# Order of the exchange transfers and size of the weight transfers in a cross-attention stage

### What is the reference?

```python
def _L0_xattn_ref(q, k, v):            # q: (4, 512, 512), k = v = ctx_512: (4, 512, 128)
    H, KV = 32, 8                      # 32 query heads, 8 key heads, head size 16
    D = E // H
    G = H // KV
    qh = q.reshape(B, S, KV, G, D).transpose(0, 2, 3, 1, 4)
    kh = k.reshape(B, S, KV, D).transpose(0, 2, 1, 3)
    vh = v.reshape(B, S, KV, D).transpose(0, 2, 1, 3)
    scores = jnp.einsum('bkgsd,bktd->bkgst', qh, kh) / scale
    weights = jax.nn.softmax(scores, axis=-1)
    out = jnp.einsum('bkgst,bktd->bkgsd', weights, vh)
    ...
# x = layernorm(x + out) follows; and for each of w_gate, w_up, w_down (2048 x 512 values):
def weight_quant(w):
    scale = 1.0 / jnp.clip(jnp.mean(jnp.abs(w)), EPS)
    wq = jnp.clip(jnp.round(w * scale), -1.0, 1.0) / scale
```

### Which lines change?

On SyncE, at a batch's change, the wait for the x exchange and the reads that need it (the next batch's keys and the queries of three groups ahead) are put behind the maxima's row of the next group. On GpSimd the weights' first fetches go in halves, each when its half has been summed; the second fetches go in quarters, spread between the operations on the chunk before; and each cut chunk is stored in halves. The amounts moved and computed are the same.

```diff
@@ -614,7 +614,8 @@
         shifted = sem("shifted")
         norm = sem("norm")
         added, moments, applied = sem("added"), sem("moments"), sem("applied")
-        raw_in = [sem("raw_in0"), sem("raw_in1")]
+        raw_in = [[sem(f"raw_in{i}{half}") for half in range(2)] for i in range(2)]
+        quarter_in = [sem("quarter_in0"), sem("quarter_in1")]
         sized, folded, sum_out, sum_in, cut_made = sem("sized"), sem("folded"), sem("sum_out"), sem("sum_in"), sem("cut_made")
         compared, ter_made = sem("compared"), sem("ter_made")
         ter_out = [sem("ter_out0"), sem("ter_out1")]
@@ -663,7 +664,6 @@
                 sp.dma_start(XP[b % 2][0], XTH[:].bitcast(F32)).then_inc(x_out, 16)
                 sp.wait_ge(m_free, drained("xt", (b, 1)))
                 sp.dma_start(XP[b % 2][1], XTL[:].bitcast(F32)).then_inc(x_out, 16)
-                sp.wait_ge(x_out, 32 * (b + 1))
 
             def stack_queries(g):
                 b, j = g // KV, g % KV
@@ -693,6 +693,7 @@
             sp.wait_ge(ctx_lo, 1)
             sp.dma_start(CP[1], CL[:].bitcast(F32)).then_inc(ctx_out, 16)
             unload_x(0)
+            sp.wait_ge(x_out, 32)
             sp.wait_ge(ctx_out, 32)
             sp.wait_ge(ones_set, 4)
             stack_keys(0, 0, 4)
@@ -705,15 +706,19 @@
                 b, j = g // KV, g % KV
                 if g >= 1:
                     sp.wait_ge(t_full, STEPS_S * g)
-                if j == 5 and b + 1 < NB:
+                exchange = j == 5 and b + 1 < NB
+                if exchange:
                     unload_x(b + 1)
-                    stack_keys(b + 1, 0, 4)
-                if g + 3 < GROUPS:
+                elif g + 3 < GROUPS:
                     stack_queries(g + 3)
                 if j == 0 and b >= 1:
                     stack_keys(b, 4, 8)
                 if g + 1 < GROUPS:
                     shift_row(g + 1)
+                if exchange:
+                    sp.wait_ge(x_out, 32 * (b + 2))
+                    stack_keys(b + 1, 0, 4)
+                    stack_queries(g + 3)
 
         @block.gpsimd
         def _(pool):
@@ -725,11 +730,19 @@
             pool.wait_ge(ones_set, 3)
             pool.memset(V[:, :, :, :, HD], 1.0).then_inc(ones_set, 1)
 
-            def fetch(c):
-                dst = WRAW[c % 2][:]
+            def fetch_quarters(c, lo, hi, arrived):
+                dst = WRAW[c % 2][:, D * lo:D * hi]
                 if c % 12 >= 8:
-                    dst = dst.rearrange("p (c n) -> p c n", c=4)
-                pool.dma_start(dst, FW["chunks"][c % 12]).then_inc(raw_in[c % 2], 16)
+                    pool.dma_start(dst.rearrange("p (c n) -> p c n", n=D), FW["chunks"][c % 12][:, lo:hi, :]).then_inc(arrived, 16)
+                else:
+                    pool.dma_start(dst, FW["chunks"][c % 12][:, D * lo:D * hi]).then_inc(arrived, 16)
+
+            def fetch_half(c, half):
+                fetch_quarters(c, 2 * half, 2 * half + 2, raw_in[c % 2][half])
+
+            def fetch_quarter(c, i):
+                if 14 <= c < 24:
+                    fetch_quarters(c, i, i + 1, quarter_in[c % 2])
 
             folds = 0
 
@@ -744,11 +757,13 @@
                 pool.wait_ge(folded, folds)
 
             def sum_weights():
-                fetch(0)
-                fetch(1)
+                for c in range(2):
+                    for half in range(2):
+                        fetch_half(c, half)
                 for c in range(12):
-                    pool.wait_ge(sized, 2 * c + 2)
-                    fetch(c + 2)
+                    for half in range(2):
+                        pool.wait_ge(sized, 2 * c + half + 1)
+                        fetch_half(c + 2, half)
                 fold(wpart[:].rearrange("p q w -> p w q"), 8)
                 pool.dma_start(FW["sums"], wpart[:, 0, :]).then_inc(sum_out, 16)
                 pool.wait_ge(sum_out, 16)
@@ -765,17 +780,24 @@
                 for c in chunks:
                     w, q = c // 4, c % 4
                     raw, ter, below = WRAW[c % 2][:], WTER[:, 0, c % 2, :], WTER[:, 1, c % 2, :]
-                    pool.wait_ge(raw_in[c % 2], 16 * (c // 2 + 7))
-                    if c >= 2:
-                        pool.wait_ge(ter_out[c % 2], 16 * (c // 2))
+                    if c < 2:
+                        for half in range(2):
+                            pool.wait_ge(raw_in[c % 2][half], 16 * 7)
+                    else:
+                        pool.wait_ge(quarter_in[c % 2], 64 * (c // 2))
+                        pool.wait_ge(ter_out[c % 2], 32 * (c // 2))
                     gp.tensor_scalar(ter, raw, cut[:, 0, w:w + 1], None, ALU.is_gt).then_inc(compared, 1)
+                    fetch_quarter(c + 13, 2)
                     gp.tensor_scalar(below, raw, cut[:, 1, w:w + 1], None, ALU.is_lt).then_inc(compared, 1)
                     pool.wait_ge(compared, 2 * c + 2)
-                    if c + 2 < 12:
-                        fetch(c + 14)
+                    fetch_quarter(c + 13, 3)
+                    fetch_quarter(c + 14, 0)
                     gp.tensor_tensor(ter, below, ter, ALU.subtract).then_inc(ter_made, 1)
                     pool.wait_ge(ter_made, c + 1)
-                    pool.dma_start(FW["scratch"][w][:, q, :], ter).then_inc(ter_out[c % 2], 16)
+                    fetch_quarter(c + 14, 1)
+                    for half in range(2):
+                        cols = slice(WCH // 2 * half, WCH // 2 * (half + 1))
+                        pool.dma_start(FW["scratch"][w][:, q, cols], ter[:, cols]).then_inc(ter_out[c % 2], 16)
 
             sum_weights()
             for b in range(NB - 1):
@@ -787,7 +809,7 @@
                     gp.tensor_scalar(X[:, b, i, :], Z[b % 2][:, i, :], ln["mean"][:, i:i + 1], ln["rstd"][:, i:i + 1],
                                      ALU.subtract, ALU.mult).then_inc(applied, 1)
             for written in ter_out:
-                pool.wait_ge(written, 16 * 6)
+                pool.wait_ge(written, 32 * 6)
 
         @block.scalar
         def _(act):
@@ -826,7 +848,7 @@
                         piece = 4 * g + s // 4
                         c, half = piece // 2, piece % 2
                         raw = WRAW[c % 2][:, WCH // 2 * half:WCH // 2 * (half + 1)]
-                        act.wait_ge(raw_in[c % 2], 16 * (c // 2 + 1))
+                        act.wait_ge(raw_in[c % 2][half], 16 * (c // 2 + 1))
                         ac.activation(raw, raw, ACT.Abs,
                                       accum_out=wpart[:, 2 * (c % 4) + half, c // 4:c // 4 + 1]).then_inc(sized, 1)
                 elif x[0] == "O":
```

### What does the profiler show before the change?

How to read it: one execution, slowest core, us unless ns; L and a number is a source line. 1 busy time by engine, 2 the same in 40 slices (tenths; PEclk the granted TensorE clock), 3 DMA queues, 4 the chain that set the end, 5 groups by cost and what they waited for, 6 DMA issues and landing times. The chain is left out here.

```text
span 2812.7 us, 34294 instructions
## 1 busy us (share of the span) xinstructions
PE 2066.3 (73%) x12308; PEld 1398.0 (50%) x12308; DVE 1822.6 (65%) x2851; ACT 1217.9 (43%) x2168; POOL 801.8 (29%) x712
## 2 busy tenths in 40 slices
PE   5999997386877886899847999994014589677760
PEld 4778775122222223555526777772003477555540
DVE  3456555476767757899963555654885433788876
ACT  2332222285556563677762322321862021556540
POOL 1211322106577511121111212131000130666654
PEclk8999998589889888999967999997555599999995
DMA  4422221655244204000013223221002000899965
GB/s 142 98 56 59 57 58 23 180 173 144 90 127 121 61 12 170 1 1 1 1 38 98 64 50 69 52 62 60 0 0 107 1 1 0 308 307 303 305 223 164
DMA packets 84875, 266.48 MB, mean 95 GB/s; under 512 B 17488, under 2 KB 19024, under 8 KB 73600
## 3 DMA queue, kind: packets, MB, share of 16 engines
q0 software_dynamic: 29856, 153.33, 18.2%
q1 hardware_dynamic: 53856, 111.01, 13.9%
q10 hardware_dynamic: 1024, 0.26, 0.0%
HBM read 171.70 MB, written 41.99 MB: 76 GB/s over the span
## 5 line engine op out<-in xcount | busy, mean ns | idle before, releaser
L875 DVE TENSOR_REDUCE x_negm<-x_M 128x2 f32<-128x1024 f32 x256 | 309.3, 1223 | 115.4 <-PE x_M L935 114.9
L824 ACT ACTIVATE x_PT<-x_T 128x512 f32<-128x512 f32 x512 | 280.2, 598 | 210.8 <-PE x_T L955 206.0
L317 ACT ACTIVATE L_attn_PT<-L_attn_T 128x512 f32<-128x512 f32 x320 | 175.4, 595 | 357.9 <-PE L_attn_T L519 357.7
L387 DVE TENSOR_REDUCE L_attn_negm<-L_attn_M 128x2 f32<-128x1024 f32 (+1 forms) x192 | 191.8, 1041 | 56.5 <-PE L_attn_M L500 56.2
L224 POOL DMA_DIRECT2D L_attn_QKS<-L_attn_HL x64 | 34.9, 546 | 598.0 <-ACT L_attn_HL L302 564.3
L955 PE MATMUL x_T<-x_QS,x_KS 49*128 49x512 f32 x512 | 144.0, 559 | 64.0 <-ACT x_PT L824 43.7
L517 PE MATMUL L_attn_T<-L_attn_QKS 97*128 97x256 f32 (+3 forms) x512 | 164.6, 383 | 10.2 <-DMA L_attn_QKS<-L_attn_mT 7.9
L964 PE MATMUL x_O<-x_PT,x_V 128*32 128x512 f32 x1024 | 160.7, 704 | 7.6 <-issue 7.6
L955 PEld LDWEIGHTS x_T<-x_QS,x_KS 49*128 49x128 f32 x512 | 53.0, 204 | 217.5 <-ACT x_PT L824 135.9
L935 PE MATMUL x_M<-x_KS,x_QS 48*128 48x512 f32 x512 | 120.7, 468 | 42.8 <-DMA x_QS<-x_xl 23.3
L498 PE MATMUL L_attn_M<-L_attn_QKS 96*128 96x384 f32 (+2 forms) x384 | 134.8, 420 | 19.2 <-DVE L_attn_XTL L361 11.5
(11 more groups left out here) (377 smaller groups left out, 5711.9 us busy)
## 6 DMA issues: line engine op xcount, KB each, us to landing
L_attn_QKS<-L_attn_HL SPq DMA_DIRECT2D x192, 128.0 KB, 4.7
L_attn_QKS<-L_attn_HL POOLq DMA_DIRECT2D x192, 128.0 KB, 4.1
moe_y_rows<-slots_YS SPq DMA_DIRECT2D x48, 256.0 KB, 7.6
x_WRAW<-in_w_gateT POOLq DMA_DIRECT2D x8, 1024.0 KB, 7.5
x_QS<-x_xh SPq DMA_DIRECT2D x128, 64.0 KB, 2.4
x_WRAW<-in_w_upT POOLq DMA_DIRECT2D x8, 1024.0 KB, 5.6
x_WRAW<-in_w_downT POOLq DMA_DIRECT2D x8, 1024.0 KB, 5.9
ffn_w<-x_WTER POOLq DMA_DIRECT2D x12, 512.0 KB, 3.6
```

The lines of the kernel that those rows point to most:

```text
L317: ac.activation(PT[:, s, bank], T[:, bank], ACT.Exp, scale=SCALE).then_inc(t_free, 1)
L387: last = ve.tensor_reduce(negm[:, g % 2, h0:h0 + nh, i], src, AX.X, ALU.max, negate=True)
L824: ac.activation(PT[:, s // 4, head(s), :], T[(STEPS_S * g + s) % 3][:], ACT.Exp, scale=SCALE).then_inc(t_free, 1)
L875: ve.tensor_reduce(negm[:, g % 2, u // 4:4:2, u % 4], m[:].rearrange("p (r k) -> p r k", r=2), AX.X, ALU.max, negate=True).then_inc(m_free, 1)
```

### What were the times without the change?

| | before |
|---|---|
| time, median of 3 runs | 2813.01 us (2809.75 to 2814.63) |
| time of the profiled execution | 2814.64 us |
| its span | 2812.7 us |
| TensorE matmul busy | 2066.3 us (73%) |
| VectorE busy | 1822.6 us (65%) |
| ScalarE busy | 1217.9 us (43%) |
| GpSimd busy | 801.8 us (29%) |
| granted TensorE clock, mean | 0.858 |

### What was expected?

GpSimd's path to the residual addition was taken to bound the kernel, the exchanges' 20 us worth nothing. Issues 22 us, less 2 (sums' store), plus 2 (clock), less 3 (overlap): 19 us, 2813 to 2832 us, range 2820 to 2840.

### What happened to the run time?

Run time went up by 0.74%.

The changed kernel takes 2826.83 us (median of 14 runs, 2816.41 to 2841.16), the kernel before 2805.86 us in 14 runs (2797.29 to 2814.71): a ratio of 1.0074, 95% interval 1.0056 to 1.0092. It is 21 us slower. The first three runs of before, shown ahead of the prediction, lie at the upper end of its 14.

The account below looks back on a forecast made before the run.

Parts of the forecast that it names:

- That VectorE's moments wait for GpSimd behind each exchange, and that GpSimd has no slack ahead of it: Some 45 to 55 us after each exchange, VectorE waits 5.32, 1.05 and 2.12 us for GpSimd's residual addition; GpSimd hardly idles.
- The sum of the issues: GpSimd's added fetches and stores, 0.56 us each: 3.3, 10.8 and about 8 us in batches 0 to 2, 22 us together.
- That they could overlap: GpSimd's issues between the two comparisons might overlap them; 3 us taken off the sum in case.
- The small terms: Weight sums' small store may land 2 us sooner; TensorE longer at the lower clock in batches 1 and 2, about 2 us.
- whatever TensorE gains at the exchange it only waits longer here: At the residual addition behind each exchange, TensorE waits behind VectorE, so the exchanges' 20 us are worth nothing.
- a few microseconds: Half a group after the exchange, this much may come back because the next batch's keys and queries are issued later.
- The strongest way to the other side: GpSimd's smaller issues mostly hidden, sums land several microseconds earlier, part of the exchange's 20 us kept: 2803 us; faster 0.07.

### Why was the prediction right, and where a step of it was not?

**The main cause of the measured outcome**, 21 us slower (ratio 1.0074): GpSimd issues the weights' second fetches in quarters and the stores in halves, each issue holds the engine for 0.54 to 0.62 us, and they stand ahead of the addition of the residual, for which VectorE's layernorm moments, and behind them TensorE, already waited. From a batch's first cut to its addition GpSimd took 33.57, 84.07 and 82.98 us and now takes 36.86, 94.88 and 91.55 us, 22.7 us more; VectorE's three waits for it grew from 8.5 to 32.9 us. The smaller transfers alone, with SyncE's order as before, gave the same ratio, 1.0074 (1.0049 to 1.0100); the new order alone gave 0.9993 (0.9974 to 1.0012). With the smaller transfers kept and one chunk of each batch moved behind the addition the ratio was 0.9975 (0.9951 to 0.9999), while the same move with whole transfers gave 1.0002: the issues cost time only as long as the addition behind them is waited for.

**That VectorE's moments wait for GpSimd behind each exchange, and that GpSimd has no slack ahead of it**: right; before, the waits were 5.32, 1.05 and 2.12 us. They are small, close to a tie: with the new order alone the second was gone.

**The sum of the issues**, predicted at 3.3, 10.8 and about 8 us for the three batches: measured 3.3, 10.8 and 8.6 us. The 11 fetches that it names for the last batch are the added ones: 14 stand where 3 stood, and only with 14 do its prices give about 8 us. That they could overlap, for which 3 us were taken off, did not happen: no issue overlaps the comparison beside it by more than 0.05 us.

**The small terms**: from the end of ScalarE's last sum to the first cut GpSimd took 19.6 us before and 17.9 us after, 1.7 us less where 2 were predicted. The moments of batch 1, from the addition to the layernorm, took 3.2 us longer behind the longer wait, those of batches 0 and 2 took 1.2 and 5.0 us less; the 2 us that it put down for the lower clock are within that scatter and not shown by a row. Predicted from the first three runs were 2813 to 2832 us, 19 us more; measured are 2805.86 to 2826.83 us, 21 us more. The prediction's level was 5 us high since its three runs of before lay 7 us above the median of 14.

**The step that failed**: "whatever TensorE gains at the exchange it only waits longer here", that is, that the 20 us won at the exchanges would be lost in longer waits for the addition. With the new order alone these waits summed to 3.8 us, less than before. Most of the gain was given back earlier, at the exchange: the maxima's row no longer waits, but the next batch's keys and queries are issued 5.0, 6.7 and 9.3 us later (counted from VectorE's copy of the maxima with which the exchange's stretch begins). Half a group after the row TensorE then waits 4.06 and 2.75 us at the first two exchanges, where it first needs them, and a stretch at the lower clock follows each wait. The group behind the first exchange's row got 5.0 us shorter and the next one 6.2 us longer. The prediction had named this return, but as "a few microseconds"; at the first exchange it was all of the gain. At the second and third the next group gave back 3.1 of 5.7 and 2.6 of 6.4 us, and the group ahead of the row grew by 1.2 and 3.3 us, at a lower granted clock (0.82 for 0.91, 0.68 for 0.90). The three exchanges together took 181.0 us for 181.7. So the 20 us did come to nothing, as forecast, but not for the reason given: in that part the forecast was lucky. With one chunk of each batch moved behind the addition, so that no wait for it was left, the new order gained nothing either (0.9986 against 1.0002, intervals that overlap widely), so GpSimd's lateness wasn't what hid it. With the keys ahead of the row and only the queries behind, TensorE waited for the row again, 5.39, 3.35 and 3.95 us, and the three exchanges together took 180.8 us. What limits the exchange in any order is thus not settled by a run of its own. The row of windows of the kernel before that covers its first wait (stretch and length, busy us and instructions of PE, PEld, DVE, ACT and POOL, granted clock, DMA share, GB/s) shows the DMA engines busy all the time, 1.06 by its reckoning:

```profile
641.43:649.78 8.35, 0.00 (x2) 0.01 (x2) 0.27 (x1) 1.44 (x4) 1.75 (x5) 0.71 1.06 240
```

This fits a limit by what has to be moved there; less to move was not tried. A fetch of 1 MB of weights, issued at 642.16 us, is under way in that stretch too; with the smaller transfers and the old order the three waits were 5.48, 4.75 and 5.09 us instead of 8.35, 5.74 and 5.84. Nor was it tried to send the next batch's keys ahead of the exchange, which they don't need: they are read from the context.

**The strongest way to the other side**, smaller issues mostly hidden: it fails on the 0.54 to 0.62 us that each of them took.

### What carries over to other kernels?

An issue on GpSimd cost nearly the same time on the engine for a quarter of a transfer as for the whole (0.55 us and 0.59 us for w_up), so count issues, not bytes, wherever that engine's next result is waited for; a transfer cut in four is paid nearly four times there, and costs nothing to speak of where the engine has time to spare. A wait taken away by sending one transfer ahead of others is won only if the others have time to spare: look at the next use of what was sent back, half a group later, before the gain is counted. And where two engines already tie at a meeting point, see what the slower of them does before any gain of the faster.

### What did the runs show of the hardware?

That the issue time on GpSimd hardly falls with the size: 0.59 us for 1 MB in one piece of w_up, 0.55 us for a quarter of it, the prediction had only assumed. The 1 MB of w_down, in four rows for each partition, took 0.83 us in one piece and 0.54 to 0.62 us a quarter.

In the kernel with one chunk moved behind the addition, a VectorE operation on 128x4 values, 0.17 us as a rule, took 4.48 us, 4.67 us and (another of the kind) 3.77 us when it fell on GpSimd's subtraction of 128x2048 values (4.08 us), and each ended within 0.05 us of it. The Trainium skill, "SBUF — State Buffer", section "SBUF: two separate sides", says that the two engines share one pair of ports as an exclusive lock, held for a whole instruction, against VectorE operations in a 2-port mode or with two SBUF inputs. By that section two SBUF inputs count only against a GpSimd operation that reads SBUF. The trace agrees for the third, which has two inputs and began 0.31 us into the subtraction. The first two have one input and began 0.37 and 0.56 us ahead of the subtraction, beside the issue before it; what held them until then, and in which mode they ran, no run here shows. For GpSimd's comparison, which reads SBUF too, the trace does not agree: beside one that ran from 693.00 to 698.43 us, VectorE's operation with two inputs at 696.76 us took 0.17 us, and one ahead of it 0.31 us (VectorE's timeline):

```profile
696.42 0.31 DVE L64 TENSOR_TENSOR x_x_ln_mean<-x_x_ln_stats 128x4 f32<-128x4 f32 x1
696.76 0.17 DVE L65 TENSOR_TENSOR x_x_ln_tmp<-x_x_ln_stats 128x4 f32<-128x4 f32 x1
```

With the smaller transfers and one chunk moved, the operation of L64 took 0.95 us, and ended 1.70 us before the comparison beside it did. Here the measurement decides.

TensorE's clock fell to its lower level (0.50 of full, 1.2 of 2.4 GHz) behind long and short waits alike: before, 0.50 from 702.20 to 722.00 us, behind a wait of 4.99 us, and 0.50 from 960.00 to 980.00 us, where TensorE's waits ahead of it were 1.79 and 1.37 us; after, 0.54 from 843.88 to 868.00 us, behind 13.48 us, but only 0.58 and 0.69 over the 20 us behind waits of 9.08 and 9.33 us. So what the lower clock costs did not grow with the wait.
